# Two graph attention layers: new order of the engines' instruction lists, new PSUM banks, 512-column mask products

## What was changed

All five engine lists and the queue of transfers are ordered anew, and the results in PSUM are given other banks. In PE's list three things are plain to see. A block of `masked_rows` had four pairs of one score product and one mask product of 256 columns; it now has, twice, two score products and one mask product of 512 columns. The values `both(1)`, `one(0)` and `one(1)` now follow each other, with no fp32r products or masks between them. The first block of masked rows moves from the end of one pass to the start of the next. In DVE's list the count of known edge types (`known`) moves away from between the two halves of the norm LN_H to before the norm LN_M, and the mask `rel1` is made a pass earlier. In POOL's list the low parts of the first two activation pieces, `att_lo` and the residual move to the end of the pass.

The diff, cut to these parts (the lists of DVE, ACT and the transfers are otherwise only reordered; a line "..." marks what is left out):

```diff
@@ -199,11 +199,11 @@
         def bank(b):
             return pair[b // 2][:, b % 2]
 
-        B_AO, B_ADEN, B_Q, B_K, B_WO, B_X1T, B_RV, B_HN = 2, 6, 7, 6, 1, 4, 4, 2
-        B_DN, B_N1T, B_FFN, B_AMT, B_X2T, B_LQ, B_LK, B_LV = 1, 1, 3, 4, 1, 4, 7, 7
+        B_AO, B_ADEN, B_Q, B_K, B_WO, B_X1T, B_RV, B_HN = 4, 5, 0, 2, 6, 3, 3, 3
+        B_DN, B_N1T, B_FFN, B_AMT, B_X2T, B_LQ, B_LK, B_LV = 0, 3, 7, 5, 6, 1, 2, 6
         B_X = 0
-        B_V, B_UP = (5, 7), (4, 6, 1, 5)
-        B_RR, B_TN, B_AR, B_AC = (0, 2, 1, 0), (0, 1, 1, 3), (3, 1, 2, 3), (2, 3, 2, 0)
+        B_V, B_UP = (1, 5), (4, 2, 7, 4)
+        B_RR, B_TN, B_AR, B_AC = (1, 2, 3, 0), (3, 3, 1, 2), (1, 2, 1, 2), (0, 2, 0, 1)
 
         ld_xt, ld_xn, ld_adj_a = sig("ld_xt", 16), sig("ld_xn", 16), sig("ld_adj_a", 16)
...
@@ -483,9 +474,23 @@
                     masked(3).then_inc(probs1_done.sem, 1)
                     if path.general:
                         further_masks(g2)
+                    pool.wait_ge(att_hi_done.sem, att_hi_done.at(g2))
+                    low(att_lo[:], att[:], att_hi[:]).then_inc(att_split.sem, 1)
+                    pool.wait_ge(ln_mv[LN_A].sem, ln_mv[LN_A].at(g2))
+                    make_rstd(LN_A, g2)
                 if g0 is not None:
                     pool.wait_ge(ln_mv[LN_O].sem, ln_mv[LN_O].at(g0))
                     make_rstd(LN_O, g0)
+                if g1 is not None:
+                    pool.wait_ge(ln_done[LN_M].sem, ln_done[LN_M].at(g1))
+                    if ran(g1, 1):
+                        pool.wait_ge(ln_done[LN_O].sem, ln_done[LN_O].at(g1 - 1))
+                    residual().then_inc(x2k_done.sem, 1)
+                if g2 is not None:
+                    pool.wait_ge(act_hi_done.sem, act_hi_done.at(g2, 1))
+                    low(act_lo[:, 0], act[:, 0], act_hi[:, 0]).then_inc(act_split.sem, 1)
+                    pool.wait_ge(act_hi_done.sem, act_hi_done.at(g2, 2))
+                    low(act_lo[:, 1], act[:, 1], act_hi[:, 1]).then_inc(act_split.sem, 1)
 
             turns(pool, body)
             pool.wait_ge(flag_ready, 1)
...
                     statistics(LN_M, res, g1)
-                if g2 is not None:
-                    dve.wait_ge(ld_adj_a.sem, ld_adj_a.at(g2))
-                    nc.vector.tensor_scalar(rel1[:], adj_a[:], 1, None, ALU.is_equal).then_inc(rel1_done.sem, 1)
+                if g2 is not None and not path.general:
+                    nc.vector.scalar_tensor_tensor(adj_a[:], adj_a[:], 0, rel1[:], ALU.is_equal, ALU.add,
+                                                   accum_out=known[:]).then_inc(known_done.sem, 1)
                 if g1 is not None:
                     dve.wait_ge(ln_mv[LN_M].sem, ln_mv[LN_M].at(g1))
-                    if ran(g1, 1):
-                        dve.wait_ge(x2k_done.sem, x2k_done.at(g1 - 1))
                     centre(LN_M, res, G2, x2)
                     dve.wait_ge(ln_mid[LN_M].sem, ln_mid[LN_M].at(g1))
                     dve.wait_ge(ln_rstd[LN_M].sem, ln_rstd[LN_M].at(g1))
@@ -865,11 +883,6 @@
                 if g0 is not None:
                     dve.wait_ge(ln_mv[LN_H].sem, ln_mv[LN_H].at(g0))
                     centre(LN_H, n1, LG1, n1)
-                if g2 is not None and not path.general:
-                    dve.wait_ge(rel1_done.sem, rel1_done.at(g2))
-                    nc.vector.scalar_tensor_tensor(adj_a[:], adj_a[:], 0, rel1[:], ALU.is_equal, ALU.add,
-                                                   accum_out=known[:]).then_inc(known_done.sem, 1)
-                if g0 is not None:
                     dve.wait_ge(ln_mid[LN_H].sem, ln_mid[LN_H].at(g0))
                     dve.wait_ge(ln_rstd[LN_H].sem, ln_rstd[LN_H].at(g0))
...
@@ -1022,9 +1022,9 @@
 
                 for k, h in enumerate((p, p + GH)):
                     for t in range(NT):
-                        dst = pair[b][:, k, t]
-                        mm(dst, stack_r[:, 0, slot(h), t * P:(t + 1) * P], stack_r[:, 1, slot(h), :], start=True, stop=False)
-                        last = mm(dst, identb[:], off_q[:, t, :], start=False, stop=True)
+                        mm(pair[b][:, k, t], stack_r[:, 0, slot(h), t * P:(t + 1) * P], stack_r[:, 1, slot(h), :],
+                           start=t == 0, stop=False, skip_group_check=True)
+                    last = mm(pair[b][:, k], identb[:], off_q[:], start=False, stop=True, skip_group_check=True)
                 return last
 
             def turn(p, b):
...
@@ -1158,26 +1158,25 @@
 
             def body(g0, g1, g2, g3):
                 if g1 is not None:
+                    pe.wait_ge(stacked_r[0].sem, stacked_r[0].at(g1))
+                    masked_rows(0, B_RR[0]).then_inc(sr_mm.sem, 1)
+                if g3 is not None:
+                    pe.wait_ge(xt_split.sem, xt_split.at(g3))
+                    projection("wq", (xt_hi, xt_lo), B_Q).then_inc(q_mm.sem, 1)
+                if g1 is not None:
+                    if ran(g1, -1):
+                        pe.wait_ge(att_a.sem, att_a.at(g1 + 1))
                     pe.wait_ge(stacked_r[1].sem, stacked_r[1].at(g1))
                     masked_rows(1, B_RR[1]).then_inc(sr_mm.sem, 1)
-                if g3 is not None:
-                    pe.wait_ge(xt_split.sem, xt_split.at(g3))
+                if g2 is not None:
+                    pe.wait_ge(att_split.sem, att_split.at(g2))
+                    if ran(g2, 1):
+                        pe.wait_ge(rv_done.sem, rv_done.at(g2 - 1))
+                    out_projection(B_WO).then_inc(wo_mm.sem, 1)
+                if g3 is not None:
                     if ran(g3, 2):
-                        pe.wait_ge(rv_done.sem, rv_done.at(g3 - 2))
...
                     if ran(g3, 1):
                         pe.wait_ge(act_done.sem, act_done.at(g3 - 1, 2))
                     score_rows(0, B_AR[0]).then_inc(sa_mm.sem, 1)
                 if g2 is not None:
-                    pe.wait_ge(act_done.sem, act_done.at(g2, 3))
                     pe.wait_ge(act_split.sem, act_split.at(g2, 1))
...
-                    pe.wait_ge(act_split.sem, act_split.at(g2))
-                    down(3)
-                if g1 is not None:
-                    if ran(g1, -2):
-                        pe.wait_ge(ashift.sem, ashift.at(g1 + 2))
+                    pe.wait_ge(probs_r.sem, probs_r.at(g1, 2))
+                    half_ffn((x2t_hi, x2t_lo), KT, True).then_inc(ffn_part.sem, 1)
                     pe.wait_ge(probs_r.sem, probs_r.at(g1))
                     row_values(B_RV).then_inc(pvr_mm.sem, 1)
-                    half_ffn((x2t_hi, x2t_lo), KT, True).then_inc(ffn_part.sem, 1)
                 if g3 is not None:
...
@@ -1271,42 +1274,36 @@
                 if g3 is not None:
                     pe.wait_ge(probs_a.sem, probs_a.at(g3, 1))
                     score_cols(2, B_AC[2]).then_inc(sta_mm.sem, 1)
-                    pe.wait_ge(probs_a.sem, probs_a.at(g3, 2))
                     if ran(g3, 2):
                         pe.wait_ge(heads_r.sem, heads_r.at(g3 - 2))
+                    score_cols(3, B_AC[3]).then_inc(sta_mm.sem, 1)
+                    pe.wait_ge(probs_a.sem, probs_a.at(g3, 2))
                     both(0).then_inc(pva_mm.sem, 1)
-                    if ran(g3, 1):
-                        pe.wait_ge(x2t_split.sem, x2t_split.at(g3 - 1))
-                    score_cols(3, B_AC[3]).then_inc(sta_mm.sem, 1)
                 if g2 is not None:
                     if ran(g2, -1):
                         pe.wait_ge(probs_a.sem, probs_a.at(g2 + 1, 3))
                     pe.wait_ge(x2t_split.sem, x2t_split.at(g2))
                     projection("lq", (x2t_hi, x2t_lo), B_LQ).then_inc(rq_mm.sem, 1)
+                    if ran(g2, -1):
+                        pe.wait_ge(probs_a.sem, probs_a.at(g2 + 1))
                     projection("lk", (x2t_hi, x2t_lo), B_LK).then_inc(rq_mm.sem, 1)
                 if g1 is not None:
-                    if ran(g1, -2):
-                        pe.wait_ge(probs_a.sem, probs_a.at(g1 + 2))
                     pe.wait_ge(ln_done[LN_H].sem, ln_done[LN_H].at(g1))
                     transposed(B_N1T, n1).then_inc(n1t_mm.sem, 1)
+                if g2 is not None:
+                    row_products(B_LV, (x2t_hi, x2t_lo), "lv").then_inc(rv_mm.sem, 1)
                 if g3 is not None:
                     pe.wait_ge(probs_a.sem, probs_a.at(g3))
                     both(1).then_inc(pva_mm.sem, 1)
-                if g1 is not None:
-                    pe.wait_ge(n1t_split.sem, n1t_split.at(g1))
-                    half_ffn((n1t_hi, n1t_lo), 0, False).then_inc(ffn_mm.sem, 1)
-                if g2 is not None:
-                    pe.wait_ge(rqk_split.sem, rqk_split.at(g2))
-                    row_products(B_LV, (x2t_hi, x2t_lo), "lv").then_inc(rv_mm.sem, 1)
-                    pe.wait_ge(stacked_r[0].sem, stacked_r[0].at(g2))
-                    masked_rows(0, B_RR[0]).then_inc(sr_mm.sem, 1)
-                if g3 is not None:
```

(117 more changed lines are left out.)

100 lines of the change are left out of this document (14 added, 86 removed).

## The computation

```python
def layer0(src, adj):                      # [64, 256, 256], 8 heads of 32; adj holds 0 or 1
    attn = softmax((src @ Wq + bq) @ (src @ Wk + bk).T / sqrt(32))   # per head
    out = sum over r in 0..3 of (attn * (adj == r)) @ (src @ Wv[r] + bv[r])
    x = layernorm(src + out @ Wo + bo, g1, beta1)
    return layernorm(x + gelu_exact(x @ W1 + b1) @ W2 + b2, g2, beta2)   # W1: 256 x 1024

def layer1(features, adj):                 # features = output of layer0
    e = leaky_relu((features @ Wq) @ (features @ Wk).T, 0.2)         # per head
    attn = softmax(where(adj > 0, e, -9e15))
    h = layernorm(attn @ (features @ Wv), g1, b1)
    return layernorm(concat(h, features) @ Wffn.T, g2, b2) + features
```

## Where the time went without the edit

| what | value |
|---|---|
| measured time, median of 3 | 3242.69 us (3242.14 to 3246.51) |
| the profiled execution: its time | 3238.28 us |
| the profiled execution: its span | 3236.1 us |
| TensorE clock granted, mean | 0.988 |
| PE matmul busy | 3114.0 us (96%), 28840 instructions |
| DVE busy | 2704.1 us (84%) |
| ACT busy | 2062.2 us (64%) |
| POOL (GpSimd) busy | 1472.0 us (45%) |
| PE busy in the stretch from 1600 to 3000 us | 1384.31 of 1400 us |
| share of PE in the chain that ended last | 81% |
| share of DVE in that chain | 13% |

### Profiler output for the unedited kernel

One profiled execution on the slowest core, in us unless ns is written; L12 is line 12 of the kernel. 1 busy time (PEld: TensorE's weight loads), 2 busy tenths in 40 slices (PEclk: granted clock), 3 DMA queues, 4 the chain that ended last, 5 costly groups with the idle time before them and its releaser, 6 DMA issues.

```text
span 3236.1 us, 77530 instructions
## 1 busy us (share of the span) xinstructions
PE 3114.0 (96%) x28840; PEld 2724.8 (84%) x28840; DVE 2704.1 (84%) x4896; ACT 2062.2 (64%) x4303; POOL 1472.0 (45%) x1549
## 2 busy tenths in 40 slices
PE   4899999999999999999999999999999999999996
PEld 3788888888888888888888888888888888888875
DVE  3788888888888888888888888888888888888884
ACT  2566666666766766766766766766666666666664
POOL 1345445445445445445445345355355455454441
PEclk7999999999999999999999999999999999999997
DMA  4334434434434434434433433433433433433431
GB/s 109 83 88 96 96 81 98 98 80 98 99 78 97 101 78 96 103 78 94 104 78 93 105 78 91 107 78 90 108 78 88 110 78 88 109 79 88 107 79 30
DMA packets 218074, 292.78 MB, mean 90 GB/s; under 512 B 31795, under 2 KB 119478, under 8 KB 218038
## 3 DMA queue, kind: packets, MB, share of 16 engines
q1 hardware_dynamic: 218038, 292.30, 38.5%
HBM read 73.02 MB, written 16.78 MB: 28 GB/s over the span
## 4 chain that ended last, share of the span: by engine, by line
PE 81%; DVE 13%; issue 2%; SPq 1%; DMA 1%; ACT 1%; DVEq 0%; POOL 0%; ACTq 0%; POOLq 0%
PE pair L981 45%; PE pair L1011 11%; PE pair L1035 7%; DVE n L739 5%; PE pair L1090 4%; PE pair L1026 4%; PE pair L1027 4%; PE pair L999 3%; PE pair L1099 2%; DVE n L733 2%; DVE n L803 1%; DVE x2t_lo L712 1%; DVE stats L724 1%; SPq L298 1%; PE pair L986 1%
## 5 line engine op out<-in xcount | busy, mean ns | idle before, releaser
L417 POOL TENSOR_TENSOR act_r_lo<-act,act_r_hi 128x512 fp32r<-128x512 f32 x256 | 335.3, 1319 | 742.8 <-DVE act_r_hi L945 538.1
L538 ACT ACTIVATE leaky_s<-leaky_s,low_r 128x256 f32<-128x256 f32 x1024 | 506.0, 499 | 2.9 <-DVE low_r L787 2.1
L423 POOL TENSOR_TENSOR probs<-probs,rel 128x512 f32<-128x512 f32 x256 | 326.3, 1295 | 127.7 <-ACT probs L559 127.7
L559 ACT ACTIVATE probs<-pair 128x1024 f32<-128x1024 f32 x256 | 256.9, 1030 | 196.0 <-PE pair L1099 196.0
L791 DVE TENSOR_REDUCE mx_a<-pair 128x4 f32<-128x1024 f32 x256 | 307.3, 1222 | 81.8 <-PE pair L1090 81.7
L532 ACT ACTIVATE leaky_s<-pair 128x1024 f32<-128x1024 f32 x256 | 261.8, 1023 | 158.3 <-PE pair L1027 158.3
L783 DVE TENSOR_TENSOR leaky_s<-pair,leaky_s 128x1024 f32<-128x1024 f32 x256 | 312.2, 1219 | 27.2 <-ACT leaky_s L532 27.1
L787 DVE TENSOR_REDUCE low_r<-leaky_s 128x4 f32<-128x1024 f32 x256 | 310.7, 1214 | 2.2
L528 ACT ACTIVATE probs<-pair 128x1024 f32<-128x1024 f32 x256 | 261.6, 1022 | 63.6 <-PE pair L1035 59.4
L423 POOL TENSOR_TENSOR leaky_s<-probs,rel 128x512 f32<-128x512 f32 x256 | 301.6, 1205 | 0.0
L411 POOL TENSOR_TENSOR rstd<-mv,eps 128x2 f32<-128x2 f32 x256 | 69.7, 272 | 479.4 <-DVE mv L728 478.2
(11 more groups left out here) (193 smaller groups left out, 9036.0 us busy)
## 6 DMA issues: line engine op xcount, KB each, us to landing
stack_a<-qk SPq DMA_DIRECT2D x768, 128.0 KB, 2.5
stack_r<-qk SPq DMA_DIRECT2D x768, 128.0 KB, 2.4
xt<-in_xT SPq DMA_DIRECT2D x64, 256.0 KB, 3.4
adj_a<-in_adjT SPq DMA_DIRECT2D x64, 256.0 KB, 3.0
xn<-in_x SPq DMA_DIRECT2D x64, 256.0 KB, 3.3
adj_q<-in_adj SPq DMA_DIRECT2D x64, 256.0 KB, 2.9
out<-n SPq DMA_DIRECT2D x64, 256.0 KB, 2.8
probs<-in_w SPq DMA_DIRECT2D x4, 512.0 KB, 4.4
```

The lines of the kernel that those rows point to most:

```text
L417: return nc.gpsimd.tensor_tensor(dst, src, hi, ALU.subtract)
L423: last = nc.gpsimd.tensor_tensor(masked_p[g][:, h], probs[:, g, h], rel1[:], ALU.mult)
L538: last = nc.scalar.activation(leaky_s[:, p % SLOTS, k, t], leaky_s[:, p % SLOTS, k, t], ACT.Exp, bias=low_r[:, p, k, t:t + 1], accum_out=d ...
```

## Timing with the edit

Run time went down by 1.1%.

The changed kernel takes 3209.53 us (median of 4 runs, 3208.84 to 3210.17), the kernel before 3242.41 us (median of 4, 3239.14 to 3246.51). The ratio is 0.9893, with a 95% interval from 0.9882 to 0.9905: 1.1% faster, 33 us, and near the 3212 us that were forecast.

What follows compares the result with a forecast made beforehand. TensorE was taken to bound the kernel: 3243 less 12 (value blocks), 6 (masks) and 18 (normed heads), plus 5 (new waits), gives about 3212 us, 8 times in 10 between 3180 and 3243.

Steps and rivals of the forecast that it cites:

- TensorE bounds the kernel: Whole kernel: PE's list runs nearly without a gap outside fill and drain; faster DVE, ACT or POOL pays only where PE waits.
- The wait for the normed heads: PE waits for the normed heads 63 times, 26.8 us in all; 18 us of it was taken as gained.
- The guess of two thirds: The share of PE's 26.8 us wait for the normed heads that was taken as gained, 18 us.
- One block of value products fewer: PE's list: leaving such a block costs 0.18 us; three a pass in place of four gives 12 us.
- The 512-column masks: Blocks of masked rows on PE: fewer type changes and longer instructions take 0.025 us off each of 256 blocks, 6 us.
- 5 us for new small waits: Loss on PE: one(1) comes sooner after the scores, and the heads' transposes sooner after their values; 5 us.
- The strongest way to a slower kernel: Joined value block waits about 1 us a pass for POOL's last mask: 64 us lost, about 3270 us; slower by over 0.2%: 0.13.

## Afterwards

### Why the prediction was right, and where only in its sum

The kernel became 33 us faster (ratio 0.9893, interval 0.9882 to 0.9905), where 3212 us were forecast and 3209.53 measured. Direction and size were right. The main cause is that DVE's count of known edge types no longer stands between centring and rescaling of the norm of the heads, so that PE waits 0.33 us less a pass for the normed heads: with that count alone put back, the changed kernel takes 3226.2 us, and with it alone moved ahead of the earlier norm LN_M the kernel before takes 3226.15 us. That is 17 to 18 of the 33 us. Point by point:

- **TensorE bounds the kernel and only its waits and its list count: right.** PE was busy 98.9% of the middle before and 99.7% after, at a granted clock of 1.00 (2.4 GHz), while DVE's busy time grew by 43 us (2704.1 to 2747.0) and the kernel became faster all the same. DVE's list matters where PE waits for it, which is now before the first transposes of the rows (PE's transposes of the second attention's first block of exponentials; below).
- **The wait for the normed heads gives 18 us of its 26.8: right**, 17 to 18 us by the two runs. The guess of two thirds has a reason that the prediction did not name. The count took 0.6 us up to the next start, but only 0.34 us of it came through to PE: with the count gone, DVE has nothing to do for 0.26 us a pass until POOL has delivered the factor for the rescaling (16.2 us in all, in the first row below; 0.3 us before). The rescaling itself then runs beside POOL's mask products, where one of its two operations takes 1323 ns (the same form without them 477 ns), and PE's wait before the transposes keeps 0.2 us a pass. The rows of the changed kernel (busy us and mean ns of one):

```profile
L740 DVE SCALAR_TENSOR_TENSOR n<-n,rstd,norm 128x256 f32<-128x256 f32 x128 | 164.4, 1323 | 16.2 <-POOL rstd L418 16.2
L740 DVE SCALAR_TENSOR_TENSOR n<-n,rstd,x2k 128x256 f32<-128x256 f32 x128 | 55.8, 477 | 0.2 <-POOL rstd L418 0.2
```

- **One block of value products fewer (32-column products, joined in one run) gives 12 us: the mechanism right, the term mis-sized twice.** The prediction took 0.18 us a pass, for leaving a block. On PE it saves 0.35 us a pass, since entering such a block costs too. In the kernel's time it gave only about 4 us: with the block split again the kernel took 3213.53 us. DVE's nearly unbroken list from the reciprocal to the first row minimum, and ACT's exponentials behind it, end later than PE's shortened list, and PE waits before the first transposes of the rows (0.41 us a pass up to their start, 0.16 us with the block split, 0.12 us with no wait).
- **The 512-column masks give 6 us: right within what can be measured.** One reading was a little high: the two products behind a block lost 0.08 us in the trace (0.32 us in place of 0.24), where the prediction put 0.10. Put alone into the old kernel they gave 8 us (3236.32 us, ratio 0.9974), and taken out of the new one they cost 4 us (3213.61 us), 0.13 and 0.07 us a pass.
- **5 us for new small waits: too low, in one place.** The wait before the first transposes of the rows was not foreseen. It is 0.29 us a pass, about 19 us, and no other new wait of note came: the transposes of the second attention's heads waited 1.4 us in all. The sum held by luck: the joined block had been taken at 12 us and not at the 22 us that PE saved, and the new waits at 5 us and not at 19, two errors of 10 and 14 us on either side.
- **The strongest way to a slower kernel, that the joined block waits for POOL's last mask product: it did not happen.** PE waited for it once, 0.5 us. It was close: POOL's masks end at 1614.93 + 4.71 = 1619.64 us and the products that read them start at 1619.92 us, and this margin of 0.28 us is the same in each of the 54 passes; in the kernel before it was 3.0 us.

```profile
1614.93 4.71 POOL L428 TENSOR_TENSOR leaky_s<-probs,rel 128x512 f32<-128x512 f32 x4
```

Taken back one at a time from the changed kernel, the three parts cost 17 + 4 + 4 = 25 us of the 33, or 0.28, 0.07 and 0.09 us of the 0.60 us a pass. These figures cannot be added up to the whole, since each time a part of the loss was given back at the same place, by a shorter wait before the first transposes of the rows: 0.06, 0.06 and 0.26 us, 0.38 us together, where the whole wait is 0.29 us. Put alone into the kernel before, which does not have that wait, the count and the masks gave more: 18 and 8 us. Added up by the distances between PE's starts, the count gives 0.34 us, the masks 0.12 and the joined block 0.35, and the new wait takes 0.29: 0.52 of the 0.60 us. The last 0.08 us were not isolated by a run. The traces show 0.12 us less where score products and down products alternate. The four blocks of score products took 2.11 us before, when two of them stood in a row, and take 1.94 us now that each stands alone, of which the down products behind them take back 0.05 us. What the other reordered waits and the new PSUM banks do was not tested by themselves and stays open.

### What to carry to other kernels

On a kernel whose busiest engine runs at 96%, look first at what stands inside the chains that end that engine's remaining waits: an operation that the chain does not need, put between two that it does, cost half a per cent here, and moving it gave half of the whole gain. Where such an operation goes matters as much: ahead of POOL's mask products it took 0.66 us, in the middle of them 1.63 us, and the kernel before with the count there took 3300.41 us. So look at what runs beside the new place, and at what stands behind it in the list. A saving in the busy engine's own list is a gain only up to the next chain of another engine that ends in it, so after each saving look for the wait that has grown.

### What the runs showed of the hardware

- A DVE operation with two inputs in SBUF that starts while POOL's products run takes longer: the count 1629 ns in place of 709, the rescaling 1323 in place of 477. DVE operations beside the same products with one input in PSUM keep their time (0.66 to 0.69 us for 512 columns). Where the count started 0.2 us before POOL's product, it kept its time (0.68 us), and the product took 1.51 us in place of 1.16. The Trainium skill, page "SBUF — State Buffer", section "SBUF: two separate sides", says that DVE operations with two SBUF inputs and GpSimd share a port pair, and that the one that starts first holds it for its whole instruction. The traces agree as far as they go: just the operations of that kind stretch, by 0.85 and 0.92 us, somewhat less than one POOL product of 1.2 us, and the count that starts first does not.
- Entering and leaving a block of 32-column value products costs PE 0.35 us together, in the sum over the blocks that were split (0.14 + 0.10 + 0.11 us), although PE shows no idle time there. No run separates whether the type or the 32-column shape makes it.
- A change between fp32r and bf16 products inside the masked rows is cheap in comparison. With two mask products of 512 columns in place of four of 256, a block has four changes fewer, and PE saved 0.12 to 0.13 us a pass, about 0.03 us for each of the four blocks of a pass. No run separates the changes from the number of products.
- Not expected: the same operation of DVE, moved behind the rescaling of the heads, made the kernel before 1.8% slower (3300.41 us), by PE's wait for a result three operations further on (55.7 us in all).
